# Attention scores from two float32r parts with two heads side by side, expert choice in four pieces, z projections spread out

**Profiler page.** One profiled execution on the slowest core, in us unless ns is written; L12 is line 12 of the kernel. 1 busy time (PEld: TensorE's weight loads), 2 busy tenths in 40 slices (PEclk: granted clock), 3 DMA queues, 4 the chain that ended last, 5 costly groups with the idle time before them and its releaser, 6 DMA issues. The chain is left out here.

```text
span 1674.7 us, 21084 instructions
## 1 busy us (share of the span) xinstructions
PE 1358.6 (81%) x7104; PEld 797.8 (48%) x7148; DVE 1039.4 (62%) x1565; ACT 827.3 (49%) x1146; POOL 610.3 (36%) x478
## 2 busy tenths in 40 slices
PE   4267686887787888774888997888887999999996
PEld 2022142343234434454434344332266888888886
DVE  3387995998699998137362643726466555455446
ACT  3567657756774662212485774866532222222221
POOL 3287787578667765020000000001122333233233
PEclk8676588898889898887999998999898999999998
DMA  5142442333143331000000000000042222222111
GB/s 169 48 153 95 161 140 82 124 131 122 69 141 123 130 124 67 0 21 0 2 1 2 2 2 3 1 28 5 3 116 70 78 88 92 86 78 75 56 63 57
DMA packets 67475, 117.63 MB, mean 70 GB/s; under 512 B 7712, under 2 KB 17184, under 8 KB 67360
## 3 DMA queue, kind: packets, MB, share of 16 engines
q1 hardware_dynamic: 67360, 116.19, 20.9%
HBM read 109.61 MB, written 6.55 MB: 69 GB/s over the span
## 5 line engine op out<-in xcount | busy, mean ns | idle before, releaser
L1251 ACT ACTIVATE probs<-banks 128x1024 f32<-128x1024 f32 (+3 forms) x320 | 269.1, 894 | 146.2 <-PE banks L1497 79.7
L551 DVE TENSOR_TENSOR_SCAN h<-decay,h_last,banks 128x512 f32<-128x512 f32 x256 | 324.9, 1270 | 0.9 <-ACT decay L312 0.9
L223 POOL TENSOR_TENSOR h<-h,c_rep 128x1024 f32<-128x1024 f32 x128 | 302.2, 2361 | 53.1 <-DVE h L551 45.1
L709 PE MATMUL banks<-du,pick 128*128 128x512 f32 x256 | 162.4, 662 | 94.7 <-DVE h L551 71.0
L1648 POOL TENSOR_TENSOR e_h_lo<-e_hid,e_h_hi 128x512 fp32r<-128x512 f32 x96 | 124.9, 1301 | 311.3 <-ACT e_h_hi L1675 311.3
L312 ACT ACTIVATE decay<-decay,a_rep 128x512 f32<-128x512 f32 x256 | 176.8, 717 | 98.5 <-DMA decay<-step_sizes 97.6
L541 DVE TENSOR_TENSOR banks<-banks,b_rep 128x512 f32<-128x512 f32 x256 | 174.0, 680 | 74.6 <-PE banks L709 73.9
L1668 ACT ACTIVATE e_silu<-banks 128x512 f32<-128x512 f32 x96 | 57.4, 598 | 310.4 <-PE banks L1819 310.4
L1710 DVE TENSOR_TENSOR e_gu<-e_silu,banks 128x512 f32<-128x512 f32 x96 | 66.0, 688 | 184.1 <-PE banks L1819 183.3
L1494 PE MATMUL banks<-qT,kT 128*128 128x512 bf16 (+3 forms) x596 | 158.3, 360 | 18.1 <-ACT probs L1251 12.9
L1507 PE MATMUL banks<-probs,v_pad 128*32 128x512 f32 (+3 forms) x1280 | 152.3, 550 | 0.0
(11 more groups left out here) (252 smaller groups left out, 2661.7 us busy)
## 6 DMA issues: line engine op xcount, KB each, us to landing
decay<-step_sizes SPq DMA_DIRECT2D x256, 256.0 KB
e_c_ring<-routing_weights SPq DMA_DIRECT2D x64, 192.0 KB, 2.9
e_c_ring<-routing_weights SPq DMA_DIRECT2D x64, 128.0 KB, 2.9
step_sizes<-v SPq DMA_DIRECT2D x4, 1024.0 KB, 4.9
e_c_ring<-routing_weights SPq DMA_DIRECT2D x64, 64.0 KB, 2.5
gu_raw<-in_gu_wT_dram SPq DMA_DIRECT2D x4, 768.0 KB, 4.8
e_gu_raw<-in_gu_wT_dram SPq DMA_DIRECT2D x4, 768.0 KB, 4.7
x_tok<-in_x_dram SPq DMA_DIRECT2D x4, 512.0 KB, 7.8
```

The costliest lines, as they stand in the source:

```text
L223: pool.tensor_tensor(h[:, Q % HELD, j:j + 2, :], h[:, Q % HELD, j:j + 2, :], c_rep[:, c % 2:c % 2 + 1, :].broadcast_to([P, 2, CHUNK]), ALU ...
L551: dve.tensor_tensor_scan(h[:, Q % HELD, j, :], decay[:, K % DECAYS, :], banks[:, U + K % 4, :], h_last[:, column(K)], ALU.mult, ALU.add).t ...
L709: pe.matmul(banks[:, U + K % 4, :], pick[:, j % 2, i, :], du[:, s, j // 2, :], start=True, stop=True).then_inc(s_uf, 1)
L1251: act.activation(probs[:, u % RING, 2 * hp:2 * hp + 2, off:], banks[:, 2 * (w % 2):2 * (w % 2) + 2, off:], ACT.Exp).then_inc(s_exp, 1)
```

**Timings so far.**

- time, median of 3 runs: 1672.27 us (1669.28 to 1676.31)
- profiled execution: its time, its span: 1676.48 us, 1674.7 us
- TensorE busy (81%), weight loads (48%): 1358.6 us, 797.8 us
- VectorE busy (62%): 1039.4 us
- ScalarE busy (49%): 827.3 us
- GpSimd busy (36%): 610.3 us
- granted TensorE clock, mean: 0.894 of full speed
- exponentials of attention (L1251), ScalarE: 320, 269.1 us busy, 146.2 us idle before them
- score matmuls (L1494), TensorE: 158.3 us busy
- weighted values (L1507), TensorE: 152.3 us busy

**Task.**

```python
# block 1: selective state space
xz = rmsnorm(x) @ in_proj_w.T; x_inner, z = split(xz)          # 512 + 512 channels
xc = silu(causal_conv4(x_inner) + conv_b)
dt = softplus(...); B, C = ...                                 # from xc @ x_proj_w.T
h[t] = exp(dt[t] * A) * h[t-1] + dt[t] * xc[t] * B[t]          # 512 channels x 16 states
y[t] = sum(h[t] * C[t]) + D * xc[t]
x = layernorm(x + (y * silu(z)) @ out_proj_w.T + x)
# block 2: MLP, hidden 1024
x = layernorm(x + fwht(silu(x @ W1.T) * (x @ W3.T)) @ W2.T)
# block 3: causal attention, 16 heads of 16, q, k and v normalised to length 1
q, k, v = (l2norm(heads(x @ w.T)) for w in (wq, wk, wv))
x = layernorm(x + softmax(mask(q @ k.T * tau)) @ v * nu)
# block 4: 32 experts of inner width 96
p = softmax(x @ gate_weight.T); keep the top 8 and renormalise
drop weights (times alpha) under 0.05, the best one stays if none is left; renormalise -> combine
x = layernorm(x + sum over experts of combine[:, e] * ((silu(g_e) * u_e) @ down_e.T))
```

**Patch.** It has three parts.

- **Scores.** q and k are split into two float32r parts instead of three bfloat16 parts. Three products of 16 rows each, with the spare rows, fill 64 partitions, so that two heads lie side by side in 128 partitions: a score matmul contracts over 64 rows, the heads of a pair use different halves of the array and follow each other directly, and their mask matmuls come after both. The slots are turned by matmuls against a float32r identity, four per turn instead of eight, over two heads at once.
- **Choice of experts.** What was "weigh" becomes "fallback" and "weigh", and the steps of the first three chunks stand in other units. The transpose of chunk 2, and with it the store of its weights, moves from attention into the first expert round. That round takes weights and chunks in another order (FIRST), with the last chunk later, and the last chunk's steps are spread over more items.
- **z.** The last two z projections of a chunk go to steps 38 and 46 and to another bank, and their silu goes beside that of the MLP's gate; the first two come at steps 15 and 17.

```diff
@@ -411,7 +411,7 @@
                     act.wait_ge(s_zp, c * EK + e + 1)
                     if e == 0 and c:
                         act.wait_ge(s_op, c)
-                    act.activation(z_silu[:, e, :], banks[:, WORK + e % 2, :], ACT.Silu).then_inc(s_z, 1)
+                    act.activation(z_silu[:, e, :], banks[:, WORK + e if e < 2 else PRE, :], ACT.Silu).then_inc(s_z, 1)
 
                 def layer_norm(k, layer, signal):
                     act.wait_ge(s_ln, (k * 2 + layer + 1) * 4)
@@ -480,14 +480,11 @@
                             tap_products(c + 1, n // 3, n % 3)
                         if c >= 2 and u == 5:
                             layer_norm(c - 2, 1, s_keep)
-                        if u == 16:
-                            z_gate(c, 0)
-                            z_gate(c, 1)
                         if post and u == 18:
                             layer_norm(c - 1, 0, s_x1)
                         if u == 19:
-                            z_gate(c, 2)
-                            z_gate(c, 3)
+                            z_gate(c, 0)
+                            z_gate(c, 1)
...
@@ -495,12 +492,15 @@
                             features1(c - 1)
                         if u in (25, 33, 41, 49):
                             n = (u - 25) // 8
+                            if pre and n == 0:
+                                inner(c + 1, 2)
+                                inner(c + 1, 3)
+                            if n >= 2:
+                                z_gate(c, n)
                             if post:
                                 gate(c - 1, 2 * n, WORK)
                                 gate(c - 1, 2 * n + 1, WORK + 1)
                             if pre and n == 0:
-                                inner(c + 1, 2)
-                                inner(c + 1, 3)
                                 keep_history(c + 1)
...
@@ -805,6 +805,8 @@
                                 if d:
                                     pe.wait_ge(s_featT, (c + 1) * DK + 1)
                                 else:
+                                    if c:
+                                        pe.wait_ge(s_z, c * EK)
                                     pe.wait_ge(s_v, c + 1)
                                     pe.wait_ge(s_xn, c + 2)
                                 to_features(x_norm, d, PRE, s_xnT)
...
@@ -856,13 +858,15 @@
                                 if u == 56:
                                     pe.wait_ge(s_hid, (k + 1) * HK)
                                 down((u - 56) // 2, (u - 56) % 2)
-                        if u in (14, 15, 17, 18):
-                            e = (14, 15, 17, 18).index(u)
-                            if u == 14 and post:
+                        if u in (15, 17, 38, 46):
+                            e = (15, 17, 38, 46).index(u)
+                            if e == 0 and post:
                                 pe.wait_ge(s_res, c)
-                            if e >= 2:
-                                pe.wait_ge(s_z, c * EK + e - 1)
-                            project(c, EK + e, WORK + e % 2, s_zp)
+                            if e == 2 and pre:
+                                pe.wait_ge(s_v, c + 2)
+                            if e == 3:
+                                pe.wait_ge(s_z, c * EK + 3)
+                            project(c, EK + e, WORK + e if e < 2 else PRE, s_zp)
 
                 for c in range(CHUNKS):
...
@@ -894,7 +898,8 @@
 
 
 
-    Q_PARTS, K_PARTS = (0, 0, 0, 1, 1, 2), (0, 1, 2, 0, 1, 0)
+    Q_PARTS, K_PARTS = (0, 1, 0), (0, 0, 1)
...
 
-    STEPS = {5: [("moments", 0)], 6: [("norm", 0)], 7: [("weights", 0)], 8: [("weights", 1)], 9: [("features 0", 0)], 10: [("features 1", 0), ("parts", 0)],
-             12: [("logits", 0), ("shift", 0)], 15: [("select", 0), ("active", 0), ("weigh", 0)], 16: [("moments", 1)], 17: [("norm", 1)], 18: [("transpose", 0)],
-             19: [("features 0", 1)], 20: [("features 1", 1), ("parts", 1)], 22: [("logits", 1), ("shift", 1)], 25: [("select", 1), ("active", 1), ("weigh", 1)],
-             27: [("moments", 2)], 28: [("norm", 2)], 29: [("transpose", 1)], 30: [("features 0", 2)], 31: [("features 1", 2), ("parts", 2)],
-             33: [("logits", 2), ("shift", 2)], 36: [("select", 2), ("active", 2)], 37: [("weigh", 2)], 39: [("transpose", 2)]}
-    EXPONENTS = {14: 0, 24: 1, 35: 2}
+    STEPS = {5: [("moments", 0)], 6: [("norm", 0)], 7: [("features 0", 0)], 8: [("features 1", 0), ("parts", 0)], 9: [("logits", 0), ("shift", 0)],
+             12: [("select", 0)], 13: [("active", 0)], 14: [("fallback", 0), ("weigh", 0)], 16: [("moments", 1)], 17: [("norm", 1), ("transpose", 0)],
+             18: [("features 0", 1), ("weights", 0)], 19: [("features 1", 1), ("parts", 1)], 20: [("logits", 1), ("shift", 1)], 21: [("weights", 1)], 23: [("select", 1)],
+             25: [("active", 1)], 26: [("moments", 2)], 27: [("norm", 2), ("fallback", 1)], 28: [("weigh", 1)], 29: [("features 0", 2)], 30: [("features 1", 2), ("parts", 2)],
+             31: [("logits", 2), ("shift", 2)], 33: [("transpose", 1)], 34: [("select", 2)], 35: [("active", 2)], 36: [("fallback", 2)], 37: [("weigh", 2)]}
+    EXPONENTS = {11: 0, 22: 1, 33: 2}
     TURNS = 4 * GH
     F32R = mybir.dt.float32r
...
@@ -930,10 +935,10 @@
 
         with ExitStack() as first:
             def first_sb(name, shape):
-                return first.enter_context(nc.sbuf_tensor(name, shape, BF16))
-
-            q_slots, k_slots = (first_sb(name, [P, TILES * GH, P]) for name in ("q_slots", "k_slots"))
-            qT, kT = ([first_sb(name, [P, GH, T])] for name in ("qT0", "kT0"))
+                return first.enter_context(nc.sbuf_tensor(name, shape, F32R))
...
         inv_of = lambda w: inv[:, w * TILES * GH:(w + 1) * TILES * GH]
+        two_heads = lambda slots, i, hp: slots[:, i * GH + 2 * hp:i * GH + 2 * hp + 2, :].rearrange("p x w -> p (x w)")
+        head_rows = lambda rows, a, h: rows[a][SLOT * (h % 2):SLOT * (h % 2) + SLOT, h // 2, :]
...
                 link(dve, dve.tensor_scalar(empty[:], empty[:], -1.0, 1.0, ALU.mult, ALU.add))
-            if step == "weigh":
+            if step == "fallback":
                 link(dve, dve.scalar_tensor_tensor(key, p_all, sign[:, 0:1], chosen, ALU.mult, ALU.mult))
                 link(dve, dve.tensor_scalar(chosen, chosen, -1.0, BIG, ALU.add, ALU.mult))
                 link(dve, dve.tensor_tensor(key, key, chosen, ALU.add))
                 link(dve, dve.tensor_reduce(mx[:], key, AX_X, ALU.max))
                 link(dve, dve.tensor_tensor(key, key, per_tile(mx[:]), ALU.is_equal))
+            if step == "weigh":
                 link(dve, dve.tensor_tensor(key, key, ramp[:].rearrange("p (o e) -> p o e", o=1).broadcast_to([P, CT, EXPERTS]), ALU.mult))
                 link(dve, dve.tensor_reduce(mx[:], key, AX_X, ALU.max))
...
@@ -1295,25 +1306,25 @@
                         dve.wait_ge(s_tau, g + 1)
                         dve.tensor_tensor(rows_of(0), rows_of(0), per_head(inv_of(0)), ALU.mult).then_inc(s_unit, 1)
                         dve.tensor_tensor(v_pad[:, a].rearrange("p i h c -> p (i h) c")[:, :, 0:HD], rows_of(2), per_head(inv_of(2)), ALU.mult).then_inc(s_unit, 1)
-                    if n in (6, 8, 10):
+                    if n in (6, 8):
                         part = (n - 6) // 2
-                        dve.wait_ge(s_left, g * 2 + part) if part else dve.wait_ge(s_unit, (g + 1) * 3)
+                        dve.wait_ge(s_left, g + 1) if part else dve.wait_ge(s_unit, (g + 1) * 3)
                         for w, (buf, parts) in enumerate(((q_slots, Q_PARTS), (k_slots, K_PARTS))):
                             for at, x in enumerate(parts):
                                 if x == part:
                                     dve.tensor_copy(buf[:, :, at * HD:(at + 1) * HD], rows_of(w)).then_inc(s_slots, 1)
-                    if n in (7, 9):
-                        part = (n - 7) // 2
+                    if n == 7:
+                        part = 0
                         dve.wait_ge(s_slots, g * SLOT_WRITES + sum(x <= part for x in Q_PARTS + K_PARTS))
                         for w, (buf, parts) in enumerate(((q_slots, Q_PARTS), (k_slots, K_PARTS))):
                             at = parts.index(part)
-                            ins = dve.tensor_tensor(rows_of(w), rows_of(w), buf[:, :, at * HD:(at + 1) * HD], ALU.subtract)
+                            ins = dve.tensor_tensor(rows_of(w), rows_of(w), buf[:, :, at * HD:(at + 1) * HD].bitcast(F32), ALU.subtract)
                         ins.then_inc(s_left, 1)
 
                 def take_turn(g, a, n, bank):
                     dve.wait_ge(s_tr, g * TURNS + n + 1)
-                    dst = (qT, kT)[n // 2 % 2][a]
-                    dve.tensor_copy(dst[:, n // 4, (n % 2) * 1024:(n % 2 + 1) * 1024], banks[:, bank, :].bitcast(BF16)).then_inc(s_trev, 1)
+                    dst = (qT, kT)[n // 4 % 2][a]
```

(109 more changed lines are left out.)

23 lines of the change are left out of this document (13 added, 10 removed).

**Forecast.** No single engine was taken to bound the kernel. Gains of 12 (z), 17 and 10 (attention), 5 (preparation) and 12 (choice) sum to 56 us, less about 2 for new waits: 1618 us, range 1585 to 1652.

**After the run.** Run time went down by 0.54%.

The kernel after takes 1663.40 us (median of 9 runs, 1661.34 to 1670.79) against 1672.27 us before (9 runs, 1669.28 to 1678.90, the same median as of the first three), a ratio of 0.9946 (95% interval 0.9928 to 0.9965): about 9 us faster. Forecast were 1618 us, with 1585 to 1652 us as the range.

What follows compares the result with a forecast made beforehand.

Steps and rivals of the forecast that it cites:

- the attention term: Attention units: 17 us from 48 units with a transpose turn at 0.35 each, plus 10 us from the other 112.
- half as many transposes: Turn units: may save 0.2 us more, or nothing if a float32r matmul of 128 columns is slower per column.
- 112 others: Attention units outside the 48 counted with a turn: they have less idle, estimated gain 10 us.
- The slower outcome that was named as a rival: Attention: halves do not overlap, turn's 0.54 doubles (26 us), diagonal units lose as much; about 1685 us; slower 0.04.
- the preparation: Before the first attention group: preparing two parts instead of three gives about 5 us.
- The row halves overlap: Turn units: two heads' score matmuls may overlap, saving 0.2 to 0.4 of 0.87 us, limited by the float32r weight load between.
- the 0.35 that the sum had: Gain in us per turn unit, 16 units in each of three groups, 17 us; ScalarE's 1.94 caps it at 0.47.
- Moving z: State-space stage: spreading the z projections over the chunk gives back 12 of 18.6 us of TensorE waits.
- The choice of experts and the first round: Last group and first expert round: choice in more pieces, other expert work ahead of the last chunk, about 12 us back.

Runs made afterwards that it cites:

- full rows and float32r: Against the whole change, every score matmul contracts over all 128 partitions, adding up two heads' scores, so it computes other scores; 1669.41 us.
- full rows and bfloat16: Against the kernel with two bfloat16 parts, every score matmul contracts over all 128 partitions, adding up two heads' scores; 1630.15 us.

**Why the prediction was wrong.**

**The main cause.** The forecast was 54 us faster; measured were 9. What failed is the attention term: a gain of 27 us was counted there, and the four groups took 16 us more (444.7 us against 428.8). The changed scores made the kernel slower. With only that part undone, it took 1650.6 us, 12.8 us less than with the whole change. Inside that part it is the type. With the two parts, the turned rows and the identity in bfloat16 and all else as changed, the kernel took 1623.0 us, so float32r costs 40.4 us where bfloat16 would stand. Two bfloat16 parts hold q and k less exactly than the three of before, so that kernel prices the type and replaces nothing.

**The step that was mis-argued: what a float32r matmul costs when it is narrow.** The forecast compared widths and counts of matmuls and took half as many transposes as a gain of 0.2 us or nothing, for a turn unit only. The weight load was mentioned between the two heads alone. But every matmul of 128 to 512 columns here has a load of its own: in float32r a load took 195 ns on average and in bfloat16 99 ns. The four float32r transposes that stand between the scores of one unit and its weighted values (a turn) took 0.60 us, eight bfloat16 ones had taken 0.54, and four in bfloat16 took 0.33. So the halved count gave nothing, and beside the masks, where scores have 128 to 512 columns, the cost came to light unhidden: four scores and four masks of 256 columns went from 0.77 to 1.07 us. In full rows and float32r they took 0.98, in row halves and bfloat16 0.86, in full rows and bfloat16 0.76: of the 0.30 us, about 0.21 go with the type and 0.09 with the row halves. The new order, masks behind both scores, cost nothing with full rows. The Trainium skill states in "TensorEngine Tiling (Array Packing)", section "Key Properties", that a change of the tiling mode drains TensorE. The 0.09 us agree in sign with that: behind a pair of masks the next score started after 0.22 us in row halves and after 0.10 or 0.11 in full rows, in either type. That the longer load is how the type costs its time is argued from these durations; no run changed the load alone, and what the runs show is the cost of the type as a whole.

**The diagonal units were the blind spot.** A unit is 512 queries against 128 keys; a turn unit has a turn in it, a diagonal unit crosses the causal mask and has its scores cut to 512, 384, 256 or 128 columns. The sum had 48 turn units and 112 others, and gave the others 10 us of gain. Sixteen of the 40 units of a group lie on the diagonal. In them ScalarE has less to do and TensorE sets the time, and they went from 1.98, 1.76 and 1.33 us to 2.17, 2.06 and 1.73. The slower outcome that was named as a rival had just this mechanism, float32r slow in 128-column matmuls with the diagonal units losing too, and slower as a whole was given a chance of only 0.04. Its price of about 1685 us let the choice and z give back 40 us, where the forecast's own terms for them and the preparation are 12, 12 and 5; with these 29 it would have been about 1695. It was nearer to the truth in attention than the forecast was, though the turn did not double (0.54 to 0.60) and the halves did overlap.

**The row halves overlap, as forecast.** Four scores of 512 columns went from 0.87 to 0.66 us, at the low end of the 0.2 to 0.4 us that were counted. In one and the same type the halves saved more: 1.03 to 0.66 us in float32r, 0.87 to 0.54 in bfloat16. So the type took back 0.12 us of each four wide scores too. With full rows instead of halves the turn unit took 2.51 instead of 2.25 and 2.38 us, and the kernel 6.0 us more; in bfloat16 the same step cost 7.2 us. But a turn unit gained only 0.1 us of the 0.35 that the sum had, because the turn grew by 0.06 and every second unit stayed at 2.38, with its scores spread over 0.80 us; why they are isn't shown.

**The clock took a share that nothing in the sum stood for.** In the third group, behind ScalarE's table loads, TensorE had a pause before and after the change. Before, the clock stayed at 2.4 GHz; after, it was at 1.2 GHz for the next two units, which took 3.01 and 2.95 us instead of 1.96 and 2.28. So about 1.7 of the third group's 5.0 us lie in these two units. In the last group the mean granted clock fell from 0.90 to 0.85. With the old scores it was 0.93 there. What tipped the clock was not isolated, so its share of the 12.8 us stays open.

**Moving z was right.** 12 us were forecast for taking the wait of 6.2 us per chunk out of TensorE's queue; the stage ended 13.9 us earlier, and with z put back the kernel took 1679.3 us, 15.9 us more, of which 9.7 lie in this stage. Two kernels with the old z ended the stage at 679.2 and 683.3 us, six with the new one at 668.8 to 671.6. The waits did not vanish, they were exchanged: VectorE waits 25.5 us less for scan inputs and 13.2 us for the late silu.

**The preparation was right.** 5 us were forecast for two parts instead of three, and 3.9 came. The 64 float32r transposes there run at the half clock, 3.5 us for 16, and the loads alone cover 13.7 of their 13.9 us; in bfloat16 this stage took 3.8 us less still.

**The choice of experts and the first round were about right.** 12 us were forecast. With the old scores, the last group and the experts together took 15.3 us less than before (542.5 us against 557.8), and the waits of 16.1 us for the choice were gone. In the whole change the last group lost by its scores what the choice gave it, and 8.6 us were left of the two stages.

**What to carry to other kernels.**

Before a product is moved from three bfloat16 parts to two float32r parts, price it by what a float32r matmul of that width takes from start to start, with a weight load of its own before it, and not by the number of parts. Here the wide scores gained 0.21 us per four, the transposes lost 0.06 per turn, and scores beside the masks lost up to 0.40 per unit. When a change acts on a loop whose units differ, sum over the kinds of unit with the engine that limits each: the cheapest units for ScalarE were the ones in which TensorE's extra time showed in full. And a change that bundles good moves with a bad one hides both: the same edits without the new scores gave 1.3%, with them 0.5%.

**What the runs showed of the hardware.**

- A float32r weight load of 128 columns took 195 ns with 64 rows and 196 ns with 128 rows, a bfloat16 one 93 and 99 ns, as the mean of their records: the type doubles it, the rows hardly matter. The Trainium skill says the same of the rows in "TensorE: Matmul & The Clock Gate", section "LDWEIGHTS (loading the stationary operand)". Their overlap is another matter: 492 float32r loads in row halves were busy for 46.4 us in all, 486 in full rows for 79.8.
- Two score matmuls of 512 columns in different row halves took 0.33 us from start to start in float32r and 0.27 in bfloat16, where two in full rows took 0.52 and 0.44. In one type the overlap was thus over a third of the time and not a half.
- After a pause of TensorE the granted clock stood at 1.2 GHz for two units of attention in one kernel (pause of 1.93 us) and stayed at 2.4 GHz in the other (pause of 1.69 us at the same place), in one execution of each.
